# Eight products on a cleared tile at the start of TensorE's program, in a pre-norm decoder layer on eight cores

### Which function is being tuned?

```python
# x: (32, 256, 256) float32
x = x + attn(layernorm(x))                  # 16 query heads, 4 key heads, top 64 keys of 256
x = x + xattn(layernorm(x), ctx, ctx, ...)  # cross attention to 120 context rows
x = x + ffn(layernorm(x))                   # 8 experts, 2 used per token

# attn, x = layernorm(x)
q, k, v = rope(x @ Wq), rope(x @ Wk), (x @ Wv) * sigmoid(x @ Wvg + bvg)
s = einsum('blhd,bsd->blhs', x @ Wqi, x @ Wki) + bi
I = einsum('blh,blhs->bls', sigmoid(x @ Wwi), sigmoid(s))   # index score
_, idx = top_k(I, 64)                                       # the keys that each row may see
out = softmax(q k[idx] * SCALE) v[idx] * sigmoid(x @ Wog + bog)
return out @ Wo
```

### What was edited?

GpSimd clears the tile `on` ahead of its first stage. Ahead of its wait for the constants TensorE waits for that, and makes eight float32 products, 128 rows by 128 columns of weights against 256 columns, all from `on`, into the first 256 columns of PSUM bank 5. Nothing reads their result; the first stage that uses the bank starts its sums anew.

```diff
 DEEP = 3
+WARM = 8
...
         first_in, rest_in = sem("first_in"), sem("rest_in")
+        blank = sem("blank")
...
         @block.gpsimd
         def _(pool):
...
+            nc.gpsimd.memset(on[:, :, :, :], 0.0).then_inc(blank, 1)
+
             for s in stages:
...
         @block.tensor
         def _(pe):
+
+            pe.wait_ge(blank, 1)
+
+            for _ in range(WARM):
+                nc.tensor.matmul(psb[5][:, 0:2 * P], on[:, 0, 0, :], on[:, 1, :, :].rearrange("p j q -> p (j q)"),
+                                 start=True, stop=True)
 
             pe.wait_ge(const_in, 48)
```

### What does the profiler show before the change?

How to read it: one execution, slowest core, us unless ns; L and a number is a source line. 1 busy time by engine, 2 the same in 40 slices (tenths; PEclk the granted TensorE clock), 3 DMA queues, 4 the chain that set the end, 5 groups by cost and what they waited for, 6 DMA issues and landing times. The chain is left out here.

```text
span 398.4 us, 9951 instructions; the slowest of 8 cores (396.7 to 398.8 us)
## 1 busy us (share of the span) xinstructions
PE 366.0 (92%) x3040; PEld 313.8 (79%) x3040; DVE 346.9 (87%) x1440; ACT 266.3 (67%) x872; POOL 214.1 (54%) x345
## 2 busy tenths in 40 slices
PE   1957989999999999999999998849999999999897
PEld 0947977888887888887889657737998998899796
DVE  4699999998889999999899985887999999898593
ACT  2654599755887777786699888765655866675141
POOL 0297468783476657468697783555073127206013
PEclk9978999999999999999999999997999999999999
DMA  7940200020001100000020003010011001000000
GB/s 183 316 156 0 81 2 2 2 79 2 2 2 24 58 2 0 2 2 2 2 56 14 26 2 107 26 27 1 15 26 35 7 13 29 27 2 2 27 2 26
DMA packets 9775, 13.87 MB, mean 35 GB/s; under 512 B 4252, under 2 KB 7164, under 8 KB 9596
## 3 DMA queue, kind: packets, MB, share of 16 engines
q1 hardware_dynamic: 9724, 13.25, 11.4%
HBM read 11.70 MB, written 1.05 MB: 32 GB/s over the span
## 5 line engine op out<-in xcount | busy, mean ns | idle before, releaser
L458 POOL TENSOR_TENSOR s_sm<-s_sm,s_rinv 128x512 f32<-128x512 f32 x64 | 66.4, 1061 | 29.3 <-DVE s_rinv L924 29.3
L621 ACT ACTIVATE s_sm<-s_sm,s_nm 128x256 f32<-128x256 f32 x128 | 63.6, 507 | 4.5 <-DVE s_nm L915 4.5
L915 DVE CUSTOM_DVE_ANT_0 s_sm<-s_ps,s_mb 128x256 f32<-128x256 f32 x128 | 47.6, 418 | 4.0 <-issue 2.9
L635 ACT ACTIVATE s_pt<-s_ps 128x512 f32<-128x512 f32 x64 | 36.3, 600 | 13.5 <-PE s_ps L1135 12.2
L1553 ACT ACTIVATE w_raw<-w_raw,nmx 128x120 f32<-128x120 f32 x112 | 42.5, 383 | 0.3 <-PEq L215 0.3
L1931 PE MATMUL x_ps<-x_x2th,wh 128*128 128x256 f32 (+1 forms) x136 | 40.4, 297 | 1.7 <-DVE x_x2tl L1661 1.5
L1931 PE MATMUL x_ps<-x_x2tl,wh 128*128 128x256 f32 (+1 forms) x136 | 38.5, 283 | 0.0
L1931 PE MATMUL x_ps<-x_x2th,wl 128*128 128x256 f32 (+1 forms) x136 | 38.5, 283 | 0.0
L1135 PE MATMUL s_ps<-idn,s_sm 128*128 128x128 f32 x256 | 37.1, 278 | 0.9 <-POOL s_sm L458 0.9
L1495 POOL TENSOR_TENSOR x_hrl<-x_hf,x_hrh 128x256 fp32r<-128x256 f32 x32 | 23.0, 738 | 27.6 <-ACT x_hrh L1609 27.4
L956 PE MATMUL s_ps<-s_pt,s_va 128*64 128x256 f32 x256 | 34.5, 391 | 0.4 <-ACT s_pt L635 0.4
(11 more groups left out here) (239 smaller groups left out, 1271.0 us busy)
## 6 DMA issues: line engine op xcount, KB each, us to landing
w_raw<-in_w SPq DMA_DIRECT2D x8, 385.0 KB, 4.1
s_sm<-in_w SPq DMA_DIRECT2D x2, 512.0 KB, 7.5
s_pt<-in_w SPq DMA_DIRECT2D x2, 512.0 KB, 7.0
w_raw<-in_w SPq DMA_DIRECT2D x1, 1024.0 KB, 5.0
s_pt<-in_w SPq DMA_DIRECT2D x2, 384.0 KB, 7.5
s_g1t<-in_w SPq DMA_DIRECT2D x2, 384.0 KB, 9.5
x<-in_x SPq DMA_DIRECT2D x1, 768.0 KB, 10.6
out_dram<-x_ob SPq DMA_DIRECT2D x3, 256.0 KB, 2.3
```

Of the source, the lines that this page charges most:

```text
L458: nc.gpsimd.tensor_tensor(two, two, rinv[:, u % DEEP, 2 * j:2 * j + 2].unsqueeze(2) .broadcast_to([P, 2, L]), ALU.mult).then_inc(pr_ready[ ...
L621: ins = nc.scalar.activation(sm[:, u % DEEP, h, :], sm[:, u % DEEP, h, :], ACT.Exp, bias=nm[:, u % DEEP, h:h + 1], scale=-1.0, accum_out=r ...
L635: fb.drained(nc.scalar.activation(pt[:, u % 2, :, j * 2 * P:(j + 1) * 2 * P], fb.bank(s)[:, :].rearrange("p (k n) -> p k n", k=T), ACT.Cop ...
L915: ins = nc.vector.tensor_tensor_reduce(out=sm[:, u % DEEP, h, :], in0=fb.bank(s)[:, i * L:(i + 1) * L], in1=mb[:, t, :], scale=-SCALE, sca ...
```

### What were the times without the change?

| | before |
|---|---|
| time, median of 3 runs | 401.71 us (401.66 to 402.43) |
| span of the profiled execution, slowest core | 398.4 us by the page's first line |
| spans of the eight cores | 396.7 to 398.8 us |
| PE busy | 366.0 us (92%), 3040 instructions |
| DVE busy | 346.9 us (87%), 1440 instructions |
| ACT busy | 266.3 us (67%) |
| POOL busy | 214.1 us (54%) |
| DMA | 13.87 MB, mean 35 GB/s |

### Did it help?

New time over old: 1.0335, so slower.

| | before | after |
|---|---|---|
| time, median of 5 runs | 402.05 us (401.66 to 402.43) | 415.0 us (414.18 to 416.31) |
| ratio, from the two executions in which cores of both dies were long | | 1.0335, 95% interval 1.0312 to 1.0359 |
| spans of the eight cores in the profiled execution | 396.7 to 398.8 us | six at 395.8 to 398.5 us, two at 411.7 us |
| granted clock, mean over the span | 0.983 to 0.987 | six at 0.974 to 0.987, two at 0.919 |

The kernel became slower by 3.2% by the medians, in all five executions; in each of them two or four cores, always two neighbours at a time, took 411 to 414 us and the others 395.5 to 399.1 us. This split between cores is the result itself, so it is told here and not left out as a disturbance: the five executions of the kernel before in the same measurement all took 401.66 to 402.43 us.

A forecast was written before the change was run, and what follows sets the result against it. It took VectorE, kept full by the top-k behind the first index scores, to carry an earlier start through the whole chain. Of 1.7 us gained there, 1.4 us reach the end: 401.7 - 1.4 = 400.3 us, range 399.2 to 402.0 us.

The forecast's parts named there:

- The eight products end before the constants arrive and cost nothing.: TensorE's start: the eight run from about 1.7 us and end between 6 and 8 us, just ahead of the constants.
- They raise the clock, and it outlives the thin stretch until 11 us.: TensorE's start: full clock by then, saving 0.09 us on each of 22 products, 2.0 us, and 0.3 us on four transposes.
- the thin stretch: Thinly loaded time on TensorE until 11 us, which the raised clock had to outlive for the saving.
- The first index scores start at 15.1 us in place of 16.77.: First sequence: scores start at about 15.1 us, 1.7 us earlier, VectorE's and ScalarE's weight splits holding part of the saving back.
- 1.4 us of it reach the end.: Behind the first scores: top-k keeps VectorE full, so the chain moves; of 1.7 us, 1.4 us reach the end.
- The time is then 400.3 us, and at worst 402.1 us.: Whole kernel: 400.3 us; 402.1 us if the eight products run past 8.40 us and push the transposes back.
- strongest counter case: TensorE's start: clock doesn't rise or falls before 11 us; 401.7 us, or 402.1 us; within 0.2% had chance 0.33.

### Why the start was right and the time wrong

The main cause of the measured 415.0 us is the granted clock. With the eight products in place, two, four or six cores of the chip become long, and in the two traces of this, with two such cores each, they fall to 0.81 of full speed at 14.3 to 14.8 us and stay there for some 160 us. In one execution those two cores took 411.7 us and the other six 397.1 us on average (395.8 to 398.5 us), 14.6 us less, and the time is that of the slowest core. Followed from instruction to instruction, such a core was 1.4 us behind an undisturbed core of its die at 59 us and 15.3 us behind at 175 us, when the 0.81 ended; at the end of the kernel it was still 15.3 us. The changed kernel was slowed in ten of eleven executions where this appeared (5 of 5 when first timed, 5 of 6 later), the kernel before in none of twelve beside them. On another chip the changed kernel was held at 0.81 for about 5 us at a time and took 400.98 us against 402.52 us.

Point by point:

- *The eight products end before the constants arrive and cost nothing.* Right. They were forecast to run from 1.7 us to between 6 and 8 us; they ran from 1.31 to 6.75 us (7.6 us on the core where the clock rose last), and the transposes started at 7.8 to 9.0 us, as before (7.8 to 8.5 us).
- *They raise the clock, and it outlives the thin stretch until 11 us.* Right for the rise, on every core: the real products began 0.12 us apart and not 0.21, and the four transposes took 0.63 us in place of 1.11, a little more than the 0.3 us that had been forecast as saved. Right for six of eight cores on the second half; two cores fell to the half clock at about 11 us, for 3.4 us. With three products in place of eight, which end at 4.2 us, the spacing was 0.21 us again and no gain stood clear of the noise (ratio 0.9986, interval 0.9971 to 1.0002). The Trainium skill, page "TensorE: Matmul & The Clock Gate", section "Part 1: The HAM clock gate", says that the low clock is the default and that activity lifts it. The traces agree: the full clock is granted from 4.1 to 6.6 us on with the eight products, and from 13.4 to 16.7 us on without them.
- *The first index scores start at 15.1 us in place of 16.77.* Right for the core that the forecast was read from, too large for the average: they started at 14.45 to 15.43 us on seven cores and at 16.36 us on the eighth, which had spent its gain at half clock; before, at 15.72 to 17.27 us. The averages over the eight cores are 16.5 us before and 15.1 us after, so the step is 1.3 us and not 1.7 us.
- *1.4 us of it reach the end.* In the time, where the clock is left nearly alone: 402.52 - 400.98 = 1.5 us on another chip. By the spans it is less. There the cores average 397.7 us over six executions against 398.4 us over 25, 0.7 us less, and in the first trace the six undisturbed cores average 397.1 us against 398.0 us for the eight before; the rest of the 1.5 us lies outside the span from the first to the last instruction, and no run says why. So that 1.4 and 1.5 us agree is in part luck. VectorE is full behind the first scores (4.96 us of 5 after), as the forecast had it.
- *The time is then 400.3 us, and at worst 402.1 us.* Wrong, and this is the step that failed. The sum and its strongest counter case allowed two levels of the clock, half and full, and took the full one as safe once it is reached. In the trace of the kernel before no core showed a third level; after the change two cores are granted 0.81, and from 60 to 160 us such a core finishes 741 matmul records where an undisturbed core of its die finishes 857. In place of a clock that stays full the runs showed 0.81 for some 160 us on at least two cores, at a price of about 15 us against a gain of 1.5 us. A saving at the front was weighed with no thought for what an altered start on all cores might do to the clock later.

What sets the fall off is settled only in part. Shown: on the chips where pairs of cores fell it came with the changed start, since the kernel before, beside it, had it in none of twelve executions; and it isn't bound to the data of the first real products, since with those 36 made from a cleared tile the kernel still took 415.85 us, five times of five, with the fall moved to 20.0 to 20.5 us, behind the first dense products that did have real data. Not shown: whether it is the full clock so early as such, the eight added products themselves, or the step from nearly idle to dense products without the half-clock stretch between them. The three kernels that would tell (three products only; zeros with no added products; real products thinned with zeros) ran on chips of which no trace shows the long fall. Nor was it tried what only two or three busy cores would do, or what a start spread in time over the cores would do.

Long cores as such don't need the change. On the two other chips the kernel before took 422.8, 440.2, 434.6 and 440.7 us in four of 52 executions, each time with all four cores of one die at a mean granted clock of 0.83 to 0.90, and kernels with the added products or with the cleared tile did the like in four of 66 (414.3 to 431.7 us). So there the change made it no more frequent. No trace of these executions is kept, and whether it is the same fall to 0.81, held for longer, stays open.

The Trainium skill, page "TensorE: Matmul & The Clock Gate", section "Seeing it yourself", in a note on a peak-current limiter, tells of a third level of 13/16, or 0.8125, for a whole die once three of its cores run dense matmuls, held while the load lasts, and not set off by operands of zeros. The level agrees with the 0.81 of the traces. The extent does not where the fall was long: two cores fell and their two die mates were never granted 0.81; the short falls on the other chips took all four cores of a die or two neighbours of them. The hold does not either: it ended at 174.5 us with TensorE busy for all 20.00 us from 160 to 180 us, and on other chips after 3 to 9 us. On zeros the traces agree: on one chip the early 0.81 of four cores was gone with zeros in the first products, on another it only came later, behind products of real data.

### What carries over to other kernels?

Raising TensorE's clock ahead of the first real work buys what the slow first products cost, here at most 1.5 us of 402, when the clock would otherwise rise in the middle of them; three float32 products were too few and eight enough. It can also cost ten times that. Whether a start at half clock protects by being a soft one is a guess that no run here settles. So judge such a change by all cores, by several executions and by more than one chip, since here the same code was 0.3% faster on one (ratio 0.9972) and 3.3% slower on another (414.85 against 401.48 us). When one pair of cores is much longer than the rest, read the granted clock by windows before looking for a wait.

### What did the hardware show that was not expected?

- A third granted level, 0.81, beside one half and full. In three traces it takes two neighbouring cores, or two such pairs, and lasts about 160 us (14.3 to 174.7 us; with zeros in the first products 20.0 to 179.5 us). In those of the two other chips it takes the four cores of one die, or two neighbours of them, for 3 to 9 us at a time, near 20, 48, 247 and 384 us, and costs so little that those cores end with the rest. The kernel before probably has the short kind too: there the cores of that die have a mean clock of 0.972 to 0.982 and the others 0.983 to 0.987, in 48 executions without a trace.
- On the chips with the long kind a pair of cores was never seen to fall while one of the two was at half clock at 11 to 14 us: in the first trace cores 2 and 4 had dropped to one half then, and the pairs 2 and 3 and 4 and 5 stayed free. That is four pairs in two traces, an observation and not a rule; cores 0 and 1 had no such drop in either and stayed free as well.
- 0.81 for 160 us cost about 15 us, half of the 30 us (0.19 times 160) that a kernel bound by TensorE alone would lose by this estimate, although TensorE counts as busy for all of 100 us of the stretch. That the chain also runs through engines whose speed doesn't change would explain it; this is argued and not shown.
